# Attention block of a fused FFN-attention-FFN kernel: key sums, early routing statistics and rank matmuls placed differently

## What was changed

The sum over the tokens of four key tiles, one reduction over a strided view, becomes an addition of two 512-element halves and one of the two 256-element halves of that. `prod_q`, which `scale` uses later, is its scratch, and DVE waits for its own result before it goes on. The statistics of early batches 9 and 10 are taken between the output additions 1 and 2 of b = 2 and 4, no longer behind the last addition; their `negate_mean` moves from behind the first `combine` of the next period to the end of this one. For batch 8 both stay as they were. `rank` moves from the middle of the four output pairs to behind the next batch's first two key products, ahead of the last output product. At the start of the second FFN's routing, the four transposes of the next batch are put inside the first two shared products, and three of ScalarE's four copies of them ahead of the SiLUs.

```diff
--- before.py
+++ after.py
@@ -596,10 +596,14 @@
                     if b == LEAD[L]:
                         if L == 0:
                             gate_tiles(r, range(NT))
-                        shared(L, n)
-                        shared(L, n + 1)
-                        for j in range(4):
-                            transpose(r + 1, j)
+                        if L:
+                            shared(L, n, first_half)
+                            shared(L, n + 1, second_half)
+                        else:
+                            shared(L, n)
+                            shared(L, n + 1)
+                            for j in range(4):
+                                transpose(r + 1, j)
                         rank(r)
                         for j in range(n + 2, end):
                             shared(L, j)
@@ -811,11 +815,11 @@
                         a_transpose(b + 1, p)
                     else:
                         transpose(BATCHES + EARLY, p)
-                    if ranked is not None and p == 2:
-                        rank(ranked)
                 if more:
                     keys(b + 1, 0)
                     keys(b + 1, 1)
+                if ranked is not None:
+                    rank(ranked)
                 outputs(b, PAIRS - 1)
                 if not more:
                     gate_tiles(BATCHES + EARLY, range(NT))
@@ -887,9 +891,14 @@
                         normalise(r + 1)
                     if b == LEAD[L]:
                         exponentials(r)
+                        if L:
+                            copy_xT(r + 1, 0)
                         shared(L, n)
+                        if L:
+                            copy_xT(r + 1, 1)
+                            copy_xT(r + 1, 2)
                         shared(L, n + 1)
-                        for j in range(4):
+                        for j in range(3 if L else 0, 4):
                             copy_xT(r + 1, j)
                         meta(r)
                         for j in range(n + 2, end):
@@ -1364,8 +1373,10 @@
             def sum_keys(b, h):
                 dve.wait_ge(s.k_copied, NT * b + 4 * h + 4)
                 wait(dve, s.ksum_spread, b)
-                TR(m.ksum_part[:, h, :], m.kq[:, 4 * h:4 * h + 4, :].rearrange("p i n -> p n i"), AX.X,
-                   ALU.add).then_inc(s.ksum_ready, 1)
+                ch.then(TT(m.prod_q.rearrange("p (i n) -> p i n", i=2), m.kq[:, 4 * h:4 * h + 2, :],
+                           m.kq[:, 4 * h + 2:4 * h + 4, :], ALU.add))
+                TT(m.ksum_part[:, h, :], m.prod_q[:, 0:C], m.prod_q[:, C:2 * C], ALU.add).then_inc(s.ksum_ready, 1)
+                dve.wait_ge(s.ksum_ready, 2 * b + h + 1)
 
             def mask(b):
                 dve.wait_ge(s.ctx_ready, b + 1)
@@ -1428,12 +1439,12 @@
             work = iter(())
             for b in range(BATCHES):
                 more = b + 1 < BATCHES
-                fresh, ranked = early_in(b, 0), early_in(b, 1)
+                fresh, ranked, following = early_in(b, 0), early_in(b, 1), early_in(b + 1, 0)
                 if fresh is not None:
                     work = choices(fresh)
                 if more:
                     combine(b + 1, 0)
-                    if fresh is not None:
+                    if b == 1:
                         negate_mean(fresh)
                     if ranked is not None:
                         steps(work, 1)
@@ -1467,6 +1478,8 @@
                     for _ in work:
                         pass
                 add(b, 1)
+                if following is not None and b:
+                    route_stats(following)
                 if fresh is not None:
                     steps(work, 2)
                 add(b, 2)
@@ -1478,8 +1491,10 @@
                 if ranked is not None:
                     for _ in slots(ranked):
                         pass
-                if early_in(b + 1, 0) is not None:
-                    route_stats(early_in(b + 1, 0))
+                if b == 0:
+                    route_stats(BATCHES)
+                elif following is not None:
+                    negate_mean(following)
 
             negate_mean(BATCHES + EARLY + 1)
             route(1)
```

## What the kernel has to compute

```python
def _L0_attn_ref(x, w_qkv, w_proj, b_proj):          # x: 8 x 1024 x 256, 16 heads of 16
    qkv = x @ w_qkv.T
    q, k, v = jnp.split(qkv, 3, axis=-1)
    q, k, v = relu(to_bhdn(q)), relu(to_bhdn(k)), to_bhdn(v)
    ksum = k.sum(axis=-1)                              # sum over the 1024 tokens
    z = 1.0 / (jnp.einsum('bhd,bhdn->bhn', ksum, q) + eps)
    context = jnp.einsum('bhdn,bhen->bhde', v, k)
    out = jnp.einsum('bhde,bhen->bhdn', context, q) * z[:, :, None, :]
    return out.transpose(0, 3, 1, 2).reshape(B, N, C) @ w_proj.T + b_proj

# the FFN: layer norm, softmax gate over 16 experts, top 2 inside the best 2 of 4 groups,
# 16 routed experts (256 -> 128 -> 256, SiLU gated) and one shared expert (256 -> 256 -> 256)
x = x + 0.5 * _L0_ffn_ref(_layernorm(x), ...)
x = x + _L0_attn_ref(_layernorm(x), w_qkv, w_proj, b_proj)
x = x + 0.5 * _L0_ffn_ref(_layernorm(x), ...)
```

## The kernel as it stood

| what | us |
|---|---|
| median of 3 runs (lowest, highest) | 1357.22 (1352.6, 1357.98) |
| profiled execution, its time | 1362.86 |
| profiled execution, its span | 1361.1 |
| PE busy, DVE busy, ACT busy, POOL busy | 1242.3, 938.7, 665.9, 699.8 |
| attention period of b = 0 (520.0 to 560.2) | 40.2 |
| periods of b = 1, 3, 5 (fresh) | 43.3, 46.6, 48.1 |
| periods of b = 2, 4, 6 (ranked) | 45.7, 45.8, 44.8 |
| period of b = 7 | 39.5 |
| statistics of one early batch on DVE in b = 2 (8 bn_stats, 8 aggregates, one addition) | 2.70, 0.64, 0.17 |

### One profiled run, no edit

One profiled execution on the slowest core, in us unless ns is written; L12 is line 12 of the kernel. 1 busy time (PEld: TensorE's weight loads), 2 busy tenths in 40 slices (PEclk: granted clock), 3 DMA queues, 4 the chain that ended last, 5 costly groups with the idle time before them and its releaser, 6 DMA issues.

```text
span 1361.1 us, 27178 instructions
## 1 busy us (share of the span) xinstructions
PE 1242.3 (91%) x7150; PEld 994.5 (73%) x7150; DVE 938.7 (69%) x3310; ACT 665.9 (49%) x1460; POOL 699.8 (51%) x848
## 2 busy tenths in 40 slices
PE   3999999999999986998998998999999999999981
PEld 3566666699999966786786877756655999999851
DVE  4585766477777756767766776667553788888676
ACT  3344442477777733543433423544412777777610
POOL 2356677488888840000410512346470888888700
PEclk9998899999999997999998899999799999999996
DMA  9622225655555533101320300112166555555399
GB/s 366 195 72 87 83 91 142 168 157 164 157 162 149 148 103 119 40 27 59 102 71 16 114 28 20 44 56 71 71 168 235 147 161 162 157 160 147 101 365 376
DMA packets 93226, 179.07 MB, mean 132 GB/s; under 512 B 17400, under 2 KB 60173, under 8 KB 91539
## 3 DMA queue, kind: packets, MB, share of 16 engines
q1 hardware_dynamic: 65910, 107.66, 25.8%
q0 software_dynamic: 26016, 67.81, 14.7%
q10 hardware_dynamic: 1152, 1.86, 0.4%
HBM read 94.80 MB, written 86.39 MB: 133 GB/s over the span
## 4 chain that ended last, share of the span: by engine, by line
PE 69%; DVE 15%; issue 5%; DMA 5%; ACT 4%; POOL 2%; SPq 0%; POOLq 0%; DVEq 0%; ACTq 0%
PE bank L651 19%; PE bank L516 10%; PE bank L661 9%; PE bank L532 6%; PE bank L642 5%; PE bank L493 4%; PE bank L760 3%; DMA w<-routed_rows 3%; PE bank L710 2%; PE bank L663 2%; PE bank L686 2%; POOL expert_rows L1525 2%; PE bank L481 2%; DVE stat L1055 1%; DVE rows L1367 1%
## 5 line engine op out<-in xcount | busy, mean ns | idle before, releaser
L1592 POOL DMA_INDIRECT routed_rows<-xn,rdest x286 | 284.0, 993 | 107.9 <-DVE rw L1318 65.3
L651 PE MATMUL bank<-rows,att 128*128 128x128 f32 x2288 | 303.9, 276 | 0.2 <-ACT att L934 0.2
L651 PEld LDWEIGHTS bank<-rows,att 128*128 128x128 f32 x2288 | 279.4, 193 | 0.9 <-ACT att L934 0.4
L1525 POOL DMA_INDIRECT expert_rows<-rows,slots x160 | 155.3, 971 | 131.9 <-DVE slots L1107 74.9
L934 ACT COPY att<-w 128x512 f32 x286 | 176.9, 618 | 17.0 <-issue 10.2
L1329 DVE SCALAR_TENSOR_TENSOR rows<-bank,tile_b,att 128x128 f32<-128x128 f32 x286 | 100.4, 351 | 109.9 <-ACT att L939 108.3
L661 PE MATMUL bank<-w,rows 128*128 x572 | 170.8, 381 | 0.0
L933 ACT COPY rows<-bank 128x256 f32<-128x256 f32 x286 | 106.4, 372 | 101.4 <-PE bank L642 100.1
L532 PE MATMUL bank<-ws,work 128*128 128x256 f32 x512 | 131.3, 405 | 5.2 <-DVE work L1240 4.6
L1340 DVE TENSOR_SCALAR xn<-bank,rw 128x256 f32<-128x256 f32 x286 | 135.8, 475 | 0.3 <-PE bank L663 0.3
L866 ACT ACTIVATE silu<-bank,bs 128x512 f32<-128x512 f32 x64 | 43.9, 686 | 164.9 <-PE bank L516 164.8
(11 more groups left out here) (201 smaller groups left out, 2262.2 us busy)
## 6 DMA issues: line engine op xcount, KB each, us to landing
rows<-expert_rows SPq DMA_DIRECT2D x286, 130.5 KB
rows<-routed_rows SPq DMA_DIRECT2D x32, 512.0 KB, 4.4
w<-routed_rows SPq DMA_DIRECT2D x10, 1024.0 KB, 16.2
w<-in_w SPq DMA_DIRECT2D x2, 4096.0 KB, 18.6
out<-xres SPq DMA_DIRECT2D x16, 512.0 KB, 15.7
xres<-in_x SPq DMA_DIRECT2D x7, 1024.0 KB, 8.7
rows<-routed_rows SPq DMA_DIRECT2D x6, 1024.0 KB, 13.2
expert_rows<-pad SPq DMA_DIRECT2D x47, 130.5 KB, 7.1
```

Of the source, the lines that this page charges most:

```text
L651: last = nc.tensor.matmul(rh_ps[t % RB][:, n * P:(n + 1) * P], m.rw13[:, t % RB, c * C + n * INTER:c * C + (n + 1) * INTER], m.rT[:, t % R ...
L1525: nc.gpsimd.indirect_dma_start(out=d.xg, out_offset=bass.IndirectOffsetOnAxis(ap=m.slots[:, slots_of(r), k, i:i + 1], axis=0), in_=m.xs[bu ...
L1592: nc.gpsimd.indirect_dma_start(out=d.yt, out_offset=bass.IndirectOffsetOnAxis(ap=m.rdest[:, n:n + 1], axis=0), in_=m.ry[:, n, :], in_offse ...
```

## Timing with the edit

The kernel now needs 1.6% less time.

| | median us | lowest, highest |
|---|---|---|
| before (4 runs beside the change) | 1357.6 | 1352.6, 1360.62 |
| after (4 runs) | 1335.76 | 1334.06, 1336.29 |

The ratio is 0.9841, with a 95% interval of [0.981, 0.9871]: 21.8 us less.

The account below looks back on a forecast made before the run. TensorE was taken to set the attention's time, its idle time lying on the path. Savings of 6.5 + 8.5 + 3.5 + 5 + 0.5 = 24 us, taken as 19, gave 1338 us, range 1328 to 1349.

Parts of the forecast that it names:

- Key sums: In the attention, two additions taking 1.1 us replace a 1.92 us reduction; about 6.5 us of TensorE's 11.2 us wait goes.
- Ranks: In the attention, TensorE's three waits for sel, 8.5 us in all, go behind some 5 us of other work.
- Statistics: For batches 9 and 10, earlier statistics and normalisation save 3.5 us of TensorE's 5.8 us wait, helping b = 3 and 5.
- Clock: In the attention, closed gaps return half the clock loss: 3 us in b = 3 and 5, 2 us in ranked periods.
- The strongest way to a slower kernel: A denser TensorE granted 0.89 in attention and routing adds 25 to 30 us, ending near 1364 us; chance of slower 0.03.
- Routing transposes: At the second routing, the moved transposes only move a wait for DVE's choices; 0.5 us saved.
- The discount from 24 to 19 us: Saving cut from 24 to 19 us: DVE nearly full in ranked periods (33.7 of 45.7 us), waits can turn into others.

## Afterwards

### Why the prediction was right, and where its terms were off

**The main cause.** TensorE sets the time of the attention, and it stood idle 15.1 us less in the profiled pair of before and after (29.2 to 14.0 us from the first keys of b = 1 to the end of the attention, of a stretch that shrank from 313.8 to 288.2 us). Nothing was taken from its work. The three moves are independent, and each was shown alone: with the key sums as two additions and nothing else the kernel took 1348.3 us, with only the ranks moved 1347.6, with only the statistics moved 1345.7, against 1356.8 for the kernel before. The idle time that each removed, 4.5, 7.8 and 5.3 us, adds up to 17.6, and the whole removed 15.1; the rest came back as new waits, 1.9 us of them for DVE's last output additions.

**Key sums: 6.5 us of TensorE's wait of 11.2 us for them were forecast to go.** The wait fell by 5.9 us, to 5.3. The two additions take 1.12 us for the reduction's 1.92, as estimated (1.1). Some of it came back: TensorE's wait for ScalarE's copies ahead of the output products rose from 3.8 to 5.3 us, and with this part alone too.

**Ranks: all 8.5 us in which TensorE waited for `sel`, DVE's choice of experts, were forecast to go.** They went, in the kernel after and with the ranks moved alone.

**Statistics: 3.5 us of TensorE's wait of 5.8 us for ScalarE's copies of the keys were forecast.** The two 2.4 us waits in b = 3 and 5 went, 4.8 us, and the one of b = 1, which no move touches, was only 1.0 us. This term was too small by 1.3 us.

**Clock: 5 us were forecast to come back, as shorter waits would cost TensorE less clock.** In the profiled pair TensorE was busy 10.5 us less in the attention for the same matmuls. But this pair overstates it. The kernel before varies from execution to execution, and its time goes with its granted clock: of the 38 executions beside the experiments the fastest took 1349.4 us at 0.965 and the slowest 1363.4 at 0.952; its profiled one is of the slow end (1362.86). At the clock of the four executions after the change, 0.960 to 0.961 and 1334.1 to 1336.3 us, the four of before that had it took 1353.7 to 1355.9 us: some 19 us more without any difference in the mean clock. So an estimate for the clock's part of the 21.8 us is 3 us by this comparison, and 6 us as what the removed idle time (15.1 in the attention, 0.5 at the second routing) leaves. Which is nearer is open; the forecast of 5 lies between.

That idle time costs clock was shown in the profiled executions where it was filled. With 2.6 us of matmuls of no use in front of each of six waits the periods of b = 2, 4 and 6 took 43.2, 43.5 and 43.2 us at a clock of 1.00, for 45.7, 45.7 and 44.8 at 0.93, 0.93 and 0.96. The times bear it out only weakly: the whole kernel took 1354.0 us, ratio 0.9974 [0.9949, 1.0]. With 5.2 us in front of each the stretch ran at 1.00 throughout, and TensorE needed 267.5 us for the work that took 284.6 before. The Trainium skill (TensorE: Matmul & The Clock Gate, What's actually happening) says that the clock is passed in full or at half, by how busy the engine has been of late. By that, matmuls behind a wait can go at half speed, and the trace of the kernel before agrees for seven of its eight waits over 2 us: behind one of 2.84 us four output matmuls took 1.91 us, elsewhere 1.03. Behind the eighth, 3.0 us for the key sums of b = 6, the matmuls were not slow.

Waits are not all of it. In the kernel before, slow matmuls also stand behind the gate matmuls of b = 3 and 5, with no wait just ahead (four of 128x256 in 2.05 us, 1.11 in b = 1). After the change they are still there (1.38 and 1.91 us), and the forecast, which took half of what b = 3 and 5 lost as coming back, named only the waits as the cause.

**The strongest way to a slower kernel, a denser TensorE granted a lower clock, did not come.** The stretch went from 0.95 to 0.98 in the profiled pair. A part of it did: the period of b = 1 became 1.9 us slower (43.3 to 45.2 us, clock 1.00 to 0.92), though its waits shrank, with slow matmuls right behind the gate matmuls of 16 columns. With the key sums alone it was the same 45.2 us, with either of the other two parts alone 43.3.

**Routing transposes: 0.5 us were forecast, as only a wait for DVE's choices would move.** Here the reading of the profile failed, and that the idle time of this piece fell by just 0.5 us (3.1 to 2.6) in the profiled pair is luck. TensorE did not wait for DVE's choices there, which had ended 4.0 us earlier, but for ScalarE's copies out of the one transpose bank, four times 0.77 us. Those waits went, and two new ones for DVE of 1.3 and 1.2 us came. The piece became 2.9 us shorter (18.3 to 15.4) because its clock was 1.00 for 0.88 as well. With this part alone it took 15.5 us, 2.1 us of the gain idle time; the kernel took 1358.3 against 1356.7 us (ratio 1.0006 [0.9977, 1.0035]), but some 2 us less than the kernel before in executions of the same clock.

**The discount from 24 to 19 us, for a nearly full DVE and for waits that turn into others.** Waits of about 4 us did come back, some of them for DVE, but DVE was not full: in b = 2, 4 and 6 it is busy 30.6 of 38.8 us after the change, at a period 6.9 us shorter. The measured terms are 15.1 us of idle time in the attention (19.2 of old waits less some 4 of new ones), 0.5 at the routing, and 3 to 6 of clock, that at the routing included, 19 to 22 us for the 21.8 of the medians; 1338 us was forecast, 1335.8 came.

### What to carry to other kernels

Where the engine that sets the time waits for a helper engine, look at what the helper did just before: a cheaper form of one operation, work moved into the helper's own idle time, or independent work of the main engine ahead of the wait each shortened the kernel by itself here, since none of them touched what the main engine does. Price the parts together, not by the time each saves alone: alone they saved 8.6, 9.2 and 11.2 us, 29.0 in sum, together 21.8. These times are known to 3.5, 5.7 and 7 us only; the idle times, 17.6 in sum and 15.1 together, say the same, from one profiled execution each. Before you price a wait, look when the engine that you blame for it was done: the choices of DVE were there 4.0 us before TensorE went on. And when the same kernel varies by 1%, put the granted clock beside each time first. The two profiled spans here differ by 7 us more than the medians: 5.3 us of that because the one of before is of the slow end at a low clock, the rest because the one after is its fastest.

### What the runs showed of the hardware

- A fp32 reduction over a strided view of 1024 elements in groups of four took 1.92 us, 1.87 ns an element, while a contiguous one of 512 elements (L1383) took 0.69 us, 1.34 ns an element, the time of an addition of 512.
- The same wait cost clock in one period and not in another: behind 3.0 us of waiting for the key sums the four matmuls that spread them took 1.53 and 1.70 us in b = 2 and 4 of the kernel before, and 1.13 us in b = 6, as behind a wait of 1.1 us.
- Slow matmuls also came with no wait ahead of them, behind 32 gate matmuls of 128x16. In the kernel before they stand there in b = 3 and 5 and not in b = 1. With 5.2 us of wide matmuls ahead of each of the six waits they were gone in all three, and the whole stretch ran at 1.00. Why the gates of b = 1 cost clock in the kernels with the new key sums and not in the others is open.
